# x1 and its tanh ahead of the mixing steps in the rows of y, scans last, and ranges transposed between table look-ups

### What does this kernel compute?

```python
def _bi_wkv(r, k, v, w, u, time_emb):          # x, side, side, per-channel w and u, cond
    decay = exp(-exp(w)) * (0.5 + 0.5 * tf)
    ek, ekv = exp(min(k, 30)), exp(min(k, 30)) * v
    # a, b: scans over time with `decay`, forward and backward, of ekv and ek
    num = nf + nb - ekv + euk * v
    den = df + db - ek + euk
    return sigmoid(r) * (num / max(den, 1e-8)) * (0.8 + 0.2 * tf)

def _L0_ffn_ref(x, ...):                        # weights dequantised from fp4
    gate, up = split(x @ w_gu.T)
    y = (silu(gate) * up) @ w_down.T
    return y / sqrt(mean(y * y) + 1e-6)

def _L1_ffn_ref(x, ...):                        # layer norm, sign scores, argmax tile,
    ...                                         # range of each tile, spline on 8 columns of each row

x = x + _L0_ffn_ref(_L0_cond_ref(x, side, side, w0, u0, cond), ...)
x = x + _L1_ffn_ref(_L1_cond_ref(x, side, side, w1, u1, cond), ...)
```

### What does the change do?

In the chunks of y on VectorE, x1 comes first, then the mixing steps, with the divisions' factors and the gate in front of the mixing with the quotient; the beta addition of the chunk two before comes after it (in the last chunk of all ahead of x1), the scans last. ScalarE's order follows: the factors' squares ahead of the quotient row, the tanh ahead of seed and exponentials, the signs after the mean. GpSimd makes ekv ahead of the low weight products in batch 0. At the end TensorE transposes the ranges after the fifth table look-up, and looks the ranges up after the sixth.

```diff
--- before.py
+++ after.py
@@ -517,12 +517,16 @@
 
             def mix(b, i):
                 _, weigh, _, cap = mixing(b, i)
-                if cap is not None and i < PAIRS:
-                    exponentials(shares[cap])
                 if weigh is not None:
                     seeded(weigh)
 
+            def mix_first(b, i):
+                cap = mixing(b, i)[3]
+                if cap is not None:
+                    exponentials(shares[cap])
+
             def iteration(b, last):
+                mix_first(b, -1)
                 mix(b, -1)
                 for j in range(PAIRS):
                     e = PAIRS * b + j
@@ -532,6 +536,7 @@
                     g.tensor_tensor(h_lo[:, j, :], Tg[:, j % 2, :], h_hi[:, j, :], ALU.subtract).then_inc(s["hidden_low"], 1)
                     if b > 0 and j == 0:
                         rows(TC * b, first=False)
+                    mix_first(b, j)
                     if b == 0:
                         for i in unpack_with(j):
                             low_product(i)
@@ -686,9 +691,11 @@
                     a.activation(junk[:, :], y_bank(c), ACT.Square, accum_out=stat[:, SSQ, c:c + 1]).then_inc(s["y_squares_summed"], 1)
                     a.wait_ge(s["y_squares_summed"], t + 1)
                     a.activation(stat[:, SSQEPS, c:c + 1], stat[:, SSQ, c:c + 1], ACT.Copy, scale=1.0 / C, bias=1e-6 / 64.0).then_inc(s["y_mean_square"], 1)
+                if first and mixes[2] is not None:
+                    squares(mixes[2])
                 if first and c == 0:
                     q1_row(t)
-                if third and t != NCH - 1:
+                if third and not first:
                     signs(t - 2)
                 if second:
                     a.wait_ge(s["variance_root"], t)
@@ -697,20 +704,20 @@
                     a.wait_ge(s["residual_added"], t)
                     a.activation(xf[:, c1, :], xf[:, c1, :], ACT.Identity, scale=stat[:, RSTD, c1:c1 + 1],
                                  bias=stat[:, NBIAS, c1:c1 + 1]).then_inc(s["normalised"], 1)
-                if first and mixes[1] is not None:
-                    seed(mixes[1])
-                if first and mixes[3] is not None:
-                    exponentials(shares[mixes[3]])
                 if first:
                     a.wait_ge(s["x1_ready"], t + 1)
                     a.activation(y_bank(c), z[:, t, :], ACT.Tanh, scale=0.5).then_inc(s["x1_tanh_ready"], 1)
                     if t == NCH - 1:
                         signs(t - 2)
                         copy_signs(NCH - TC)
-                    if mixes[2] is not None:
-                        squares(mixes[2])
+                    if mixes[1] is not None:
+                        seed(mixes[1])
+                    if mixes[3] is not None:
+                        exponentials(shares[mixes[3]])
                     a.wait_ge(s["mixed_ready"], t + 1)
                     a.activation(stat[:, NMEAN, c:c + 1], stat[:, SUM, c:c + 1], ACT.Copy, scale=-1.0 / C).then_inc(s["mean_ready"], 1)
+                    if third and t != NCH - 1:
+                        signs(t - 2)
                 if first and c + 1 < TC:
                     q1_row(t + 1)
 
@@ -954,15 +961,18 @@
             pe.wait_ge(s["chosen_copied"], B - 1)
             look_up(range(4))
             turn_chosen(B - 1)
-            look_up(range(4, 8))
+            look_up(range(4, 5))
             pe.wait_ge(s["ranges_updated"], B)
             for i in range(2):
                 nc.tensor.transpose(ps[0:TILES, 3, P * i:P * (i + 1)], run[:, i, :], ident[:, :]).then_inc(s["ranges_turned"], 1)
+            look_up(range(5, 6))
             pe.wait_ge(s["ranges_in_parts"], 3)
+            pe.wait_ge(s["chosen_copied"], B)
             for c in range(NCH):
                 last = nc.tensor.matmul(ps[:, Y0 + 1, 12 * c:12 * (c + 1)], ohT[:, c * P:(c + 1) * P],
                                         look_part[:, :, :].rearrange("p a b -> p (a b)"), start=True, stop=True)
             last.then_inc(s["range_looked_up"], 1)
+            look_up(range(6, 8))
 
 
         @block.vector
@@ -1163,35 +1173,41 @@
                 products(i)
             divide(3)
 
-            def rows(t, first=True, second=True, third=True, mixes=(None, None, None, None), start=None, middle=None):
+            def rows(t, first=True, second=True, third=True, mixes=(None, None, None, None), start=None, ahead=None):
 
 
                 c, c1, c2 = t % TC, (t - 1) % TC, (t - 2) % TC
                 scan, w, r, _ = mixes
-                if third:
-                    v.wait_ge(s["gamma_applied"], t - 1)
-                    nc.vector.tensor_tensor(xf[:, c2, :], xf[:, c2, :], bet[:, :], ALU.add).then_inc(s["beta_applied"], 1)
-                if start:
-                    start()
-                add_own(w)
-                floor_under(w)
+                def shift():
+                    if third:
+                        v.wait_ge(s["gamma_applied"], t - 1)
+                        nc.vector.tensor_tensor(xf[:, c2, :], xf[:, c2, :], bet[:, :], ALU.add).then_inc(s["beta_applied"], 1)
+
                 if first:
+                    if t == NCH - 1:
+                        shift()
+                    if ahead:
+                        ahead()
                     v.wait_ge(s["y_root"], t + 1)
                     v.wait_ge(s["first_rows_loaded" if t < TC else "rows_loaded"], 16 if t < TC else 16 * (B - 1))
                     nc.vector.scalar_tensor_tensor(z[:, t, :], y_bank(c), stat[:, RS, c:c + 1], z[:, t, :],
                                                    ALU.mult, ALU.add).then_inc(s["x1_ready"], 1)
-                if not first:
+                    if start:
+                        start()
+                    add_own(w)
                     first_factor(r)
-                if first:
-                    if middle:
-                        middle()
+                    floor_under(w)
+                    second_factor(r)
+                    gate_input(r)
                     v.wait_ge(s["x1_tanh_ready"], t + 1)
                     v.wait_ge(s["quotient_rows"], t + 1)
                     nc.vector.scalar_tensor_tensor(xf[:, c, :], y_bank(c), 1.0, xf[:, c, :], ALU.add, ALU.mult,
                                                    accum_out=stat[:, SUM, c:c + 1]).then_inc(s["mixed_ready"], 1)
-                    first_factor(r)
-                second_factor(r)
-                gate_input(r)
+                    if t < NCH - 1:
+                        shift()
+                else:
+                    shift()
+                    weigh_and_divide(w, r)
                 if scan is not None:
                     scans(scan)
 
@@ -1280,9 +1296,10 @@
                     if b == 0 or j >= 2:
                         mix(b, j)
                 for c in range(TC):
+                    low = splits(b, PAIRS + c - 1) if c > 0 else []
                     rows(TC * b + c, second=c > 0, third=c > 1, mixes=mixing(b, PAIRS + c),
-                         start=lambda: (mix_first(b, PAIRS + c), split_base(b + 1, splits(b, PAIRS + c - 1) if c == TC - 1 else [])),
-                         middle=lambda: split_base(b + 1, splits(b, PAIRS + c - 1) if 0 < c < TC - 1 else []))
+                         start=lambda: (mix_first(b, PAIRS + c), split_base(b + 1, low if c < TC - 1 else [])),
+                         ahead=lambda: split_base(b + 1, low if c == TC - 1 else []))
                     if b == B - 1:
                         for i in ((0, 1), (2,), (), ())[c]:
                             ranges(i)
```

### What did one profiled run look like?

The page is one execution under the profiler, slowest core; times in us unless marked ns, Lnnn a source line. Parts: engine busy times, 40 slices in busy tenths (PEclk is TensorE's granted clock), DMA queues, the critical chain, the costliest instruction groups (busy, mean ns, idle before and its releaser), DMA issues.

```text
span 601.3 us, 6121 instructions
## 1 busy us (share of the span) xinstructions
PE 407.9 (68%) x1866; PEld 185.2 (31%) x1878; DVE 494.4 (82%) x712; ACT 326.9 (54%) x628; POOL 359.3 (60%) x299
## 2 busy tenths in 40 slices
PE   0000156777866689869796997897879979996800
PEld 0000012233323234324352443343424424543500
DVE  3989847899998948999986789999867799486597
ACT  2643603555546877545666774465677544358405
POOL 2484674977765674765666567467474844536146
PEclk9999997898899899979887999797979989998555
DMA  7500020000024010001000210001000000220004
GB/s 253 194 18 17 1 70 17 19 17 18 19 86 159 19 70 19 27 11 35 19 35 1 70 37 17 19 17 37 18 1 11 26 0 1 101 80 0 1 1 107
DMA packets 14513, 25.06 MB, mean 42 GB/s; under 512 B 3152, under 2 KB 3344, under 8 KB 14480
## 3 DMA queue, kind: packets, MB, share of 16 engines
q1 hardware_dynamic: 13040, 24.62, 11.6%
q0 software_dynamic: 1440, 0.04, 0.7%
HBM read 20.42 MB, written 4.24 MB: 41 GB/s over the span
## 4 chain that ended last, share of the span: by engine, by line
DVE 44%; PE 19%; issue 18%; ACT 6%; POOL 5%; POOLq 0%; DVEq 0%; ACTq 0%
DVE F L1034 11%; DVE G L1041 7%; DVE F L1050 3%; PE ps L938 3%; PE ps L940 3%; PE ps L939 3%; DVE G L1066 3%; DVE ps L1058 3%; PE ps L835 2%; DVE Tg L1266 2%; DVE Tg L1270 2%; PE ps L836 2%; PE ps L837 2%; DVE xs L1215 2%; PE ps L885 2%
## 5 line engine op out<-in xcount | busy, mean ns | idle before, releaser
L835 PE MATMUL ps<-base_hi,wg_hi 128*128 128x512 f16 x352 | 140.8, 400 | 79.2 <-DVE Tg L1266 42.1
L836 PE MATMUL ps<-base_lo,wg_hi 128*128 128x512 f16 x352 | 140.1, 398 | 0.0
L837 PE MATMUL ps<-base_hi,wg_lo 128*128 128x512 f16 x352 | 139.7, 397 | 0.0
L532 POOL TENSOR_TENSOR h_lo<-Tg,h_hi 128x512 f16<-128x512 f32 x44 | 51.9, 1179 | 98.8 <-ACT h_hi L788 98.7
L938 PE MATMUL ps<-wd_hi,h_hi 128*128 128x512 f16 x176 | 70.8, 402 | 30.2 <-DVE xf L1190 17.3
L788 ACT ACTIVATE h_hi<-Tg 128x512 f16<-128x512 f32 x44 | 27.7, 629 | 108.5 <-DVE Tg L1270 108.5
L1041 DVE TENSOR_TENSOR_SCAN G<-ps,F 128x512 f32<-128x512 f32 x64 | 78.9, 1275 | 1.1
L835 PEld LDWEIGHTS ps<-base_hi,wg_hi 128*128 128x128 f16 x352 | 35.6, 101 | 134.1 <-DVE Tg L1266 53.7
L419 POOL TENSOR_TENSOR ekv<-E,vs 128x512 f32<-128x512 f32 x32 | 40.7, 1271 | 54.8 <-ACT E L582 34.3
L940 PE MATMUL ps<-wd_hi,h_lo 128*128 128x512 f16 x176 | 70.0, 398 | 0.6
L939 PE MATMUL ps<-wd_lo,h_hi 128*128 128x512 bf16 x164 | 66.0, 403 | 0.0
(11 more groups left out here) (169 smaller groups left out, 890.5 us busy)
## 6 DMA issues: line engine op xcount, KB each, us to landing
kbuf<-in_kT SPq DMA_DIRECT2D x32, 256.0 KB, 3.1
xTb<-in_xT SPq DMA_DIRECT2D x4, 1024.0 KB, 5.0
z<-in_x SPq DMA_DIRECT2D x4, 1024.0 KB, 10.7
out<-z SPq DMA_DIRECT2D x16, 256.0 KB, 2.7
h_lo<-in_gu_pack SPq DMA_DIRECT2D x1, 704.0 KB, 6.5
xf<-in_gu_scale SPq DMA_DIRECT2D x1, 704.0 KB, 7.8
z<-in_dn_pack SPq DMA_DIRECT2D x1, 640.0 KB, 11.7
h_hi<-in_dn_scale SPq DMA_DIRECT2D x1, 640.0 KB, 12.2
```

What stands on the lines that cost most here:

```text
L532: g.tensor_tensor(h_lo[:, j, :], Tg[:, j % 2, :], h_hi[:, j, :], ALU.subtract).then_inc(s["hidden_low"], 1)
L835: nc.tensor.matmul(dst, wg_hi[:, m, cols], base_hi[:, m, :], start=(m == 0), stop=False)
L836: nc.tensor.matmul(dst, wg_hi[:, m, cols], base_lo[:, m, :], start=False, stop=False)
L837: return nc.tensor.matmul(dst, wg_lo[:, m, cols], base_hi[:, m, :], start=False, stop=(m == CT - 1))
```

### How fast was the old version?

| | before |
|---|---|
| median of three runs | 602.71 us |
| the profiled execution's own time | 603.06 us |
| its span | 601.3 us |
| VectorE (DVE) busy | 494.4 us, 82% |
| TensorE (PE) busy | 407.9 us, 68% |
| GpSimd (POOL) busy | 359.3 us, 60% |
| ScalarE (ACT) busy | 326.9 us, 54% |
| mean granted TensorE clock | 0.903 |

### Faster or slower?

New time over old: 1.020, so slower.

The changed kernel takes 614.60 us, the median of four runs (613.94 to 615.59), against 602.55 us beside it, also of four (602.10 to 603.23): 12.05 us more, a ratio of 1.020 with a 95% interval of 1.018 to 1.022. The profiled execution took 613.94 us; its span is 612.2 us, 10.9 more than before.

The account below looks back on a forecast made before the run. The bound was taken to be the hand-over from one batch's y chunks to the next batch's first gate product, three times. 602.7 + 16.5 (later gate products) + 3 (slower matmuls) - 3.3 (end) = 618.9; predicted 618.5 us, 607 to 627.

Parts of the forecast that it names:

- The main cause: Hand-over from one batch's y chunks to the next batch's first gate product, three times: claimed to be where the loss falls.
- The start of the gate product: At each of three hand-overs the next batch's first gate product was to start 5.5 us later, 16.5 in all.
- Chunk 1's x1 held by GpSimd's root: Third hand-over: x1 can't start before GpSimd delivers its root, about 433.8, so VectorE idles there.
- Chunk 1's mixing with the quotient: Third hand-over: behind splits, factors and gate it starts near 440.1 instead of 438.31; TensorE's fourth y chunk 1.8 us later.
- Chunk 2's root and x1: Third hand-over: the denominator's floor slips by 2.7 us, with seed and GpSimd's queue behind it, so both come 2.7 later.
- Chunk 2's mixing 1.9 us more: Third hand-over: this mixing now follows split, factors and gate, which was to add 1.9 us.
- ScalarE's signs ahead of the last quotient row: Hand-over: signs behind a later beta addition and ahead of the fourth quotient row were to add 0.9 us.
- The slower first gate products: After TensorE idles over 4 us, its first gate matmuls run at half pace: 1 us per hand-over, 3 in all.
- The ranges transposed between table look-ups at the end: End of kernel: transposing after fewer look-ups takes some 3.3 us out of a 4.07 us wait, all on the path.
- the GpSimd reordering in batch 0 frees nothing that VectorE waited for: Batch 0: GpSimd's new order was claimed to free nothing VectorE waited for; the sum has no term for it.
- the forecast sum: Whole kernel: 602.7 + 16.5 + 3 - 3.3 = 618.9 us.

### Why was the prediction right, and where it was not?

**The main cause, rightly forecast.** The prediction put the loss into the hand-overs between batches, from the last chunks of y (128 rows each) to the next batch's first gate product. The new order of the mixing inside the y chunks of VectorE and ScalarE cost 18.6 us: with it undone and the rest of the change kept, the kernel took 595.96 instead of 614.60 us (17.5 us between the two profiled spans). The loss sits in the three hand-overs, 6.1, 6.5 and 6.8 us, where VectorE, ScalarE and GpSimd release one another in order; with the old order and the rest of the change the first of them lost 1.7 us and the others nothing. It has three parts, taken away one after the other: the division's factors and gate in front of the mixing with the quotient (put back behind it, 607.33 us, 7.3 less); the signs and the beta addition behind it (put back in front as well, 603.09 us, another 4.2 less); and the rest of the order, with x1 ahead of the denominator's floor (all put back, 595.96 us, another 7.1 less). The parts don't simply add: the signs and the beta addition put back alone gave 1.9 us (612.70), not 4.2. The gate product came 0.6 us earlier per hand-over that way, held by chunk 2's mixing, and 0.8 with the divisions out of the way. The larger difference lies behind it: from the gate products to the silu products the three hand-overs took 1.0 us more in all when only the signs and the beta addition were put back, and 1.3 less when the divisions had been put back first.

**The start of the gate product: 5.5 us each, measured 4.9.** The prediction walked the chain of the third hand-over step by step, and its steps stand in the trace, all with the 7.30 us taken off that had accrued before. Chunk 1's x1 held by GpSimd's root until 433.8: measured 433.75. Chunk 1's mixing with the quotient near 440.1: 439.85. Chunk 2's root and x1 2.7 us late through the denominator's floor, ScalarE's seed and GpSimd's queue: the floor came 2.6 late and x1 2.2, since one of GpSimd's products took 1.25 instead of 1.73 us. Chunk 2's mixing 1.9 us more behind split, factors and gate: 1.9. ScalarE's signs ahead of the last quotient row 0.9: 0.8. All three hand-overs show 4.9 us.

**The slower first gate products: 1 us each, measured 1.1, 1.6 and 1.9.** The prediction saw that TensorE would idle over 4 us before the gate products and counted half-pace matmuls behind it. It did idle 4.8, 4.3 and 4.0 us, and the stretch from the first gate product to VectorE's first product with its result (the silu product) took 8.4, 8.9 and 9.2 us instead of 7.3. The term was undersized by 1.6 us in all.

**The ranges transposed between table look-ups at the end: 3.3 us, measured 3.1** in the trace of the changed kernel, where VectorE's wait fell from 4.07 to 0.97 us, and 3.4 with that part alone on the kernel before (599.16 against 602.57 us).

**The step that failed: "the GpSimd reordering in batch 0 frees nothing that VectorE waited for".** With ekv ahead of the low weight products batch 0's last pair came 5.3 us earlier, and done alone that took 3.2 us off the whole time (599.35 us). The sentence holds from 112 to 134 us of the trace before, where no scan waited for ekv, but not beside the first pair: there the scan waited 2.32 us, and 0.79 after the change. A larger part was no wait at all: two of VectorE's weight products took 2.50 us beside GpSimd's low products and 0.69 us without them, while a third took 2.49 instead of 1.64. In a list of waits a slowed instruction is not seen. Not all of the 5.3 us is this reordering's: the kernel with TensorE's part of the change alone also gained 0.7 us on the one before between batch 0's first and last pair.

**Where luck came in.** The other terms made up the forecast sum almost exactly, since two errors cancelled: the prediction had 16.5 + 3 - 3.3 = 16.2 us of loss, and the same terms measured make 14.8 + 4.6 - 3.1 = 16.3 us. Batch 0's 5.3 us taken off leave 11.0, and the two profiled spans differ by 10.9 us (612.2 and 601.3).

**What stays open.** That the last 7.1 us come from x1 standing ahead of the floor is read from a trace and was not run by itself: the kernel with divisions, signs and beta addition put back (603.09 us) also had ScalarE's squares ahead of the quotient row and the tanh ahead of the seed. In its third hand-over x1 of chunk 1 waits 1.51 us for GpSimd's root, the floor behind it starts 1.7 us later than before, and so do ScalarE's seed, GpSimd's queue and chunk 2's x1; the gate product comes 1.5 us later. ScalarE had done the squares and the tanh and waited 3.05 us for that floor, so they don't stand in this chain. About as much (1.1 to 1.7 us in each hand-over) came from the lower clock behind it.

### What carries over to other kernels?

Filling an idle slot of a few tenths of a microsecond on the busiest engine with work that stood behind it delays whatever that engine releases next: ask of each instruction moved forward which result of another engine it overtakes, and count the detour through those engines' queues, not the slot. Delays undone one by one need not add up: the signs and the beta addition put back alone gave 1.9 us, with the divisions out of the way 4.2, and most of that difference lay in TensorE's pace behind the hand-over. And read instructions that take longer than their likes, not only waits, when you ask what a reordering on a neighbouring engine may free.

### What did the runs show of the hardware?

A VectorE product of two f16 tiles in SBUF (128x1024) took 0.69 us alone and 2.50 us when it started 0.36 us into a GpSimd product of 2.30 us on tiles in SBUF; it ended 0.56 us after that one did. Two others that began 0.35 and 0.38 us into a GpSimd product, of 1.44 us in the kernel before and of 2.32 us in the changed one, took 1.64 and 2.49 us and each ended 0.55 us after it. So the length follows the GpSimd product's end, which fits an instruction that stands still until then and not one that runs slowly throughout. The Trainium skill, *SBUF — State Buffer*, section *Who interferes with whom*, says the same: a VectorE instruction with two inputs in SBUF contends with a GpSimd instruction that reads SBUF, and the one that comes second blocks. This trace agrees, 2.50 against 0.69 us.

A delay ahead of TensorE's work was paid for twice. In the changed kernel the gate products came 4.9 us late and then took 1.1 to 1.9 us longer to the first result, at a granted clock of 0.79 instead of 1.00 in the third hand-over's stretch, its matmuls 0.43 instead of 0.22 us apart at first. The Trainium skill, *TensorE: Matmul & The Clock Gate*, section *Wait — 56ns, not 53.3ns?*, states 426.7 ns from start to start for 512 columns at 1.2 GHz and 215.7 at 2.4 GHz, and this trace agrees with both. And work that is done sooner can lose by it: in the kernel with the old order in the chunks and the two other parts kept, the fourth y chunk of batch 0 ran at full pace throughout and took 7.3 us instead of 9.5. Gaps of 2.70 and 1.03 us followed, the gate products fell to the lower clock from the fourth on (granted clock 0.81 in the stretch) and took 8.99 instead of 7.31 us to the first result, and 1.7 of the 5.1 us that batch 0 had gained were gone.
